# One-neighbour attention and ternary feed-forward on eight cores: picks before biases, first bias by columns, w1 behind one weight piece, a new order on every engine

## The chip, the cores and the metric

One Trainium2 chip, all eight NeuronCores, one launch. Each core computes 256 of the 2048 rows of the output on its own, with no exchange between cores. The metric is the device time of the slowest core in microseconds; a run's time is the median over executions. TensorE, VectorE, ScalarE and GpSimd compute; SyncE issues most DMAs. In rows of the profile they are PE (PEld for its weight loads), DVE, ACT, POOL and SP.

## The reference, cut to what matters

Four graphs of 512 nodes with 512 features. Layer norm of `x` decides which nodes are neighbours, a two-layer graph attention (8 heads of 64) runs on `ctx_512`, its output is added to `x`, and a feed-forward layer with quantized activations (8 bits per row) and ternary weights follows.

```python
e = jax.nn.leaky_relu(attn_self[:, :, None] + attn_neigh[:, None, :], 0.2)
e = e + MASK_VAL * (1.0 - adj)[None, :, :]          # MASK_VAL = -1e10
out = jnp.einsum('hnm,hmo->hno', jax.nn.softmax(e, axis=-1), feat) + b[:, None, :]
h = jax.nn.elu(out)                                  # two such layers
x = x + xattn(ctx_512, layernorm(x), W0, a_self0, a_neigh0, b0, W1, a_self1, a_neigh1, b1)
x = x + bitlinear(silu(bitlinear(layernorm(x), W1)), W2)
# bitlinear: activations rounded to 127 / max|row|, weights to {-1, 0, 1} * mean|W|
```

`adj` is the normalized `x` itself, so the mask is so strong that each node attends to the one neighbour with the largest entry of its row. The kernel computes that case and a proof that it holds; a verdict at the end would start a general version, which isn't run here.

## The kernel before, in words

A core owns two tiles of 128 rows (`OT` = 2) of one graph (`RT` = 4 tiles). The work runs through five engines, each with an order written out by hand at the end of its program (`sync_program` L545, `gpsimd_program` L566, `tensor_program` L653, `scalar_program` L804, `vector_program` L927); semaphores join them. The stages:

*Attention.* The four tiles of `x` arrive first. VectorE finds each row's largest (`largest` L930), ScalarE writes the sign of the difference (`others` L808), TensorE transposes the own tiles' signs (`turn_other` L666) and VectorE turns them into picks (`copy_pick` L940). `two_hops` (L673) multiplies picks by signs in 16 products into two PSUM banks, ScalarE copies each half (`copy_hops` L831), `turn_ctx` (L684) multiplies by the context, ScalarE copies `yT` (L886), and `gat_first` (L692) multiplies by `w0`. The first layer's bias plus 1 had been put into PSUM by `bias_first` (L658), one-row fp32 products of `b_plus` and a row of ones; `exp_first` (L836) on ScalarE and `elu_first` (L952) on VectorE make the ELU in two halves of 512 columns. `gat_second` (L701) multiplies by `w1`, tile 0 then tile 1, onto the second layer's bias (`bias_second` L663); `exp_second`, `elu_second` and `add_attention` (L841, L960, L965) give the sum with `x`.

*Weights.* The two weight matrices (4 MB each) come in nine pieces each (`FF_LOADS`: seven of 512 KB, two of 256 KB). ScalarE and VectorE sum their magnitudes (`sum_piece` L818 and L945; the list `SUMS` L500 says who sums which piece), `weight_total` (L717) adds over partitions on TensorE, and `weight_scale` (L998) makes the scale. Then ScalarE, VectorE and GpSimd round the pieces (`round_piece`; the list `ROUND` L504 says who), and VectorE clips pairs of pieces (`clip` L1011), which frees a group of products.

*Feed-forward.* `centre`, `largest_of_x`, `round_x` (L970 to L989) quantize a tile of `x`; `turn_x` (L724) transposes it, `copy_xT` (L851, L935) copies it, `root` (L616) on GpSimd and `dequant_x` (L992) make its scale. `hidden(t, f)` (L731) is a group of four products of 512 columns, `silus` (L856) the activation of two groups, `hidden_max` and `scale_h` (L1019, L1024) the row's scale, `round_h` (L627, L1030) the rounding, `turn_h` and `copy_hT` (L743, L866, L1040) the transposes, `project` (L750) the output products, in steps of eight that alternate between the tiles, and `result` (L1046) the end. Each tile's result is stored when it is done (tile 0 on SyncE's queue L564, tile 1 on ScalarE's L925).

`keep_clock` (L654) fills TensorE with products on zeros that nobody reads. SyncE's queue holds the loads in this order: four tiles of `x`, context, `w0`, three pieces of the first matrix, four chunks of `w1`, the rest. ScalarE's queue loads the two biases.

## Time and profile before

| | |
|---|---|
| median of 3 runs | 68.78 us (68.57 to 72.3) |
| the profiled execution | 68.86 us, slowest core's span 67.4 us (core 4) |
| spans of the cores | 65.0 to 67.4 us |
| busy: PE, DVE, ACT, POOL | 54.1, 40.0, 40.8, 28.4 us |
| mean granted clock, core 4 | 0.949 |
| HBM read, written | 11.02 MB, 0.52 MB |

Times in rows are microseconds from the start of the core's span, unless marked ns. Busy PE includes the fills. "Granted clock" is the share of full speed that TensorE was given in a stretch. A VectorE or ScalarE instruction overlaps the next by somewhat under 0.1 us.

### The profile page before, as it was taken

The page shows a single profiled execution, that of the slowest core. Times are in us where ns is not written, and L with a number is a line of the kernel's source. Part 1 is how long each engine was busy: PE and PEld are TensorE (multiplying, and loading weights), DVE is VectorE, ACT ScalarE, POOL GpSimd, SP SyncE. Part 2 cuts the span into 40 slices and gives each one's busy share as a digit, 9 for nine tenths or more (in the row PEclk, how much of TensorE's full clock was granted, in tenths as well). Part 3 has the DMA queues.
Part 4 walks back from the last instruction along what each step waited for, and adds up shares of the span by engine and source line. Part 5 has one row for each costly group of instructions (what it writes and reads, how often), then busy time and mean ns, then how long its engine had stood idle before and what let it go on. Part 6 is the DMA issues. An engine that isn't in the chain of part 4 may idle for free.

```text
span 67.4 us, 786 instructions; the slowest of 8 cores (65.0 to 67.4 us)
## 1 busy us (share of the span) xinstructions
PE 54.1 (80%) x224; PEld 26.1 (39%) x228; DVE 40.0 (59%) x81; ACT 40.8 (61%) x66; POOL 28.4 (42%) x52
## 2 busy tenths in 40 slices
PE   0999999999899999999706991699999297999000
PEld 0327653466573444346202330333547063443000
DVE  4061039500019953997899999963689999924400
ACT  2625004874579917999999289939999992000000
POOL 4820399998788400040995000287299200000000
PEclk9999999999999999999999559955999999999999
DMA  0796999899999999999999300000000000000340
GB/s 2 199 287 208 322 288 284 288 340 284 322 357 321 325 370 337 275 301 357 321 346 299 123 5 5 0 0 0 0 0 0 0 0 0 10 0 10 156 173 7
DMA packets 4332, 11.67 MB, mean 173 GB/s; under 512 B 481, under 2 KB 481, under 8 KB 4322
## 3 DMA queue, kind: packets, MB, share of 16 engines
q1 hardware_dynamic: 4176, 11.28, 53.5%
q10 hardware_dynamic: 146, 0.27, 1.0%
q8 instruction: 4, 0.07, 0.4%
q14 instruction: 6, 0.05, 0.4%
HBM read 11.02 MB, written 0.52 MB: 171 GB/s over the span
## 4 chain that ended last, share of the span: by engine, by line
PE 60%; ACT 19%; DVE 6%; issue 5%; POOL 2%; ACTq 0%; DVEq 0%
PE bank_pair L656 14%; PE bank_pair L705 10%; PE bank_pair L759 9%; PE bank_pair L739 7%; PE bank_pair L660 6%; ACT w2q L822 5%; ACT hidden L863 5%; ACT w2q L828 5%; ACT hqT L869 4%; PE bank_pair L678 3%; PE bank_pair L664 3%; PE bank_pair L696 3%; PE bank_pair L688 3%; POOL w1q L624 2%; DVE w1q L1017 2%
## 5 line engine op out<-in xcount | busy, mean ns | idle before, releaser
L656 PE MATMUL bank_pair<-clock_fill 128*128 128x512 bf16 x45 | 14.2, 458 | 1.8 <-DVE clock_fill L1065 1.6
L739 PE MATMUL bank_pair<-w1q,xqT 128*128 128x512 bf16 x32 | 10.7, 504 | 4.6 <-DVE w1q L1017 2.7
L656 PEld LDWEIGHTS bank_pair<-clock_fill 128*128 128x128 bf16 x48 | 5.1, 113 | 7.9 <-issue 3.5
L739 PEld LDWEIGHTS bank_pair<-w1q,xqT 128*128 128x128 bf16 x32 | 3.7, 121 | 11.0 <-issue 7.5
L759 PE MATMUL bank_pair<-w2q,hqT 128*128 128x512 bf16 x31 | 7.2, 379 | 0.4 <-ACT hqT L869 0.4
L705 PE MATMUL bank_pair<-w,hT 128*128 128x512 f32 x16 | 7.0, 592 | 0.0
L811 ACT ACTIVATE other_than_largest<-x_graph,top 128x512 bf16<-128x512 f32 x4 | 2.8, 718 | 6.8 <-DVE top L933 6.8
L822 ACT ACTIVATE w2q<-ff_raw 128x1024 bf16<-128x1024 f32 (+1 forms) x7 | 6.9, 983 | 0.0
L949 DVE TENSOR_REDUCE w_sums<-ff_raw 128x1 f32<-128x1024 f32 (+1 forms) x7 | 6.7, 984 | 0.0
L573 POOL TENSOR_TENSOR hidden<-hidden 128x1024 f32<-128x1024 f32 (+8 forms) x9 | 6.0, 668 | 0.7
L618 POOL TENSOR_SCALAR x_var_eps<-x_sumsq 128x1 f32<-128x1 f32 x2 | 0.4, 190 | 13.3 <-ACT x_squares L848 13.3
L863 ACT ACTIVATE hidden<-bank_pair,x_dequant 128x1024 f32<-128x1024 f32 x4 | 4.3, 1109 | 2.6 <-PE bank_pair L739 2.6
L956 DVE SCALAR_TENSOR_TENSOR elu_exp_first<-elu_exp_first,bank_pair 128x512 f32<-128x512 f32 x2 | 1.4, 686 | 7.3 <-ACT elu_exp_first L838 7.3
L1021 DVE TENSOR_REDUCE h_block_max<-hidden 128x1 f32<-128x1024 f32 x4 | 4.8, 1212 | 1.3 <-ACT hidden L863 1.3
L579 POOL TENSOR_TENSOR hidden<-x_graph 128x2048 f32<-128x2048 f32 x1 | 3.6, 3601 | 4.0 <-DMA x_graph<-in_x 4.0
L624 POOL TENSOR_SCALAR w1q<-ff_raw,w_scale 128x1024 int16<-128x1024 f32 x3 | 4.3, 1445 | 2.0 <-DVE w_scale L1003 2.0
L759 PEld LDWEIGHTS bank_pair<-w2q,hqT 128*128 128x128 bf16 x32 | 3.0, 98 | 4.2 <-DVE w2q L1017 1.1
L705 PEld LDWEIGHTS bank_pair<-w,hT 128*128 128x128 f32 x16 | 3.0, 190 | 3.5 <-issue 3.3
L828 ACT ACTIVATE w1q<-ff_raw,w_scale 128x1024 int16<-128x1024 f32 x4 | 4.2, 1132 | 0.0
L822 ACT ACTIVATE w1q<-ff_raw 128x1024 bf16<-128x1024 f32 x4 | 4.2, 1049 | 0.0
L933 DVE MAX8 top<-x_graph 128x8 f32<-128x512 f32 x4 | 2.7, 688 | 2.4 <-DMA x_graph<-in_x 2.4
L1017 DVE TENSOR_SCALAR w1q<-w1q 128x2048 bf16<-128x2048 int16 x4 | 3.8, 952 | 0.4 <-POOL w1q L624 0.4
(106 smaller groups left out, 89.1 us busy)
## 6 DMA issues: line engine op xcount, KB each, us to landing
ff_raw<-in_ff SPq DMA_DIRECT2D x14, 512.0 KB, 14.8
w<-in_w SPq DMA_DIRECT2D x5, 256.0 KB, 10.6
x_graph<-in_x SPq DMA_DIRECT2D x4, 256.0 KB, 3.5
ff_raw<-in_ff SPq DMA_DIRECT2D x4, 256.0 KB, 15.4
ctx<-in_ctxp SPq DMA_DIRECT2D x1, 266.0 KB, 5.6
out<-result SPq DMA_DIRECT2D x1, 256.0 KB, 2.0
out<-result ACTq DMA_DIRECT2D x1, 256.0 KB, 3.2
b<-in_b ACTq DMA_DIRECT2D x1, 4.0 KB
```

Source lines behind the costliest of these rows:

```text
L573: link(nc.gpsimd.tensor_tensor(rows[:, :, 0:width], rows[:, :, 0:width], rows[:, :, width:2 * width], ALU.add))
L624: nc.gpsimd.tensor_scalar(piece(wqi, i, j), piece(raw, i, j), wscale[:, i:i + 1], 0.0, ALU.mult, ALU.add).then_inc(rounded[i]["pool"], 1)
L656: nc.tensor.matmul(unused, fill[:, 0:P], fill[:], start=True, stop=True)
L705: last = nc.tensor.matmul(ps_g[t], hT[:, c * OWN + t * P:c * OWN + (t + 1) * P], w1[:, c, :], start=False, stop=(c == KD - 1))
L739: last = nc.tensor.matmul(ps_1[t][f], xqT[:, t, kc, :], w1q[:, f, kc, :], start=(kc == 0), stop=(kc == KD - 1))
L759: last = nc.tensor.matmul(ps_out[t], hqT[:, t, kc, :], w2q[:, kc, :], start=(kc == 0), stop=(kc == KF - 1))
L822: nc.scalar.activation(halves(wq, i, first, count), halves(raw, i, first, count), ACT.Abs, accum_out=wsums[:, i, n:n + 1]).then_inc(summed ...
L828: nc.scalar.activation(piece(wqi, i, j), piece(raw, i, j), ACT.Copy, scale=wscale[:, i:i + 1]).then_inc(rounded[i]["act"], 1)
L863: nc.scalar.activation(hid[:, t, first * D:(first + count) * D], src[:, at:at + count * D], ACT.Silu, scale=xdq[:, t:t + 1]).then_inc(silu ...
L949: nc.vector.tensor_reduce(wsums[:, i, n:n + 1], halves(raw, i, first, count), AX.X, ALU.add, apply_absolute_value=True).then_inc(summed[i] ...
L1017: nc.vector.tensor_scalar(wq[i][:, s], wqi[i][:, s], -1.0, 1.0, ALU.max, ALU.min).then_inc(wq_done[i], 1)
L1021: link.add(nc.vector.tensor_reduce(hmx[:, t, n:n + 1], hid[:, t, first * D:(first + count) * D], AX.X, ALU.max, apply_absolute_value=True))
```

## The change

The signs of the own tiles are transposed right behind nine fills. `bias_first` is gone: the first layer's bias comes as four columns of the context load, added by ScalarE in the exponential and by VectorE in the ELU. The ELU's operations run on four chunks of 256 columns, `min(e, 1) - 1` first (`low_first`), then `max(z + b, low)`. `b_plus` becomes 128 rows, zero but for the first, and both `bias_second` come as full-row products before the neighbour products. `two_hops` goes neighbour by neighbour, each behind a wait for its own sign. The hop copies and the copy of `yT` move from ScalarE to VectorE. `w1` is loaded behind one weight piece and not three. The split of sums, roundings and clips changes on all engines; `round_h`, `turn_h` and `copy_hT` work on halves, `dequant_h` moves to GpSimd, and the output products go in groups of four, by order 2, 3, 1, 0, with tile 0 ahead of tile 1. Tile 0's result is stored on ScalarE's queue, tile 1's on SyncE's. The general version isn't changed.

```diff
--- before.py
+++ after.py
...
-    ones_row = sb("ones_row", [1, OWN], FP32)
...
-    b = sb("b", [1, 2 * D], FP32)
-    b_plus = sb("b_plus_1", [1, 2 * D], FP32)
+    b = sb("b", [1, D], FP32)
+    b_plus = sb("b_plus_1", [P, D], FP32)
...
-    ps_0 = bank[4:6]
+    ps_0 = [bank[k][:, 0:OWN] for k in (4, 5, 2, 3)]
...
-    SUMS = [[("dve", 0, 2), ("act", 2, 2), ("act", 4, 2), ("dve", 6, 2), ("dve", 8, 2), ("act", 10, 2), ("act", 12, 2),
-             ("dve", 14, 1), ("dve", 15, 1)],
-            [("act", 0, 2), ("act", 2, 2), ("act", 4, 2), ("dve", 6, 2), ("act", 8, 2), ("act", 10, 2), ("act", 12, 2),
-             ("act", 14, 1), ("dve", 15, 1)]]
-    ROUND = [["dve", "pool", "act", "act", "pool", "act", "pool", "act"],
-             ["act", "act", "act", "dve", "dve", "dve", "pool", "pool"]]
+    B0_COLS = slice(RT * F_IN + 16, RT * F_IN + 16 + KD)
+
+    SUMS = [[("act", 0, 2), ("dve", 2, 2), ("dve", 4, 2), ("act", 6, 2), ("act", 8, 2),
+             ("dve", 10, 2), ("act", 12, 2), ("act", 14, 1), ("dve", 15, 1)],
+            [("dve", 0, 2), ("act", 2, 2), ("act", 4, 2), ("act", 6, 2), ("dve", 8, 2),
+             ("act", 10, 2), ("dve", 12, 2), ("act", 14, 1), ("act", 15, 1)]]
+    ROUND = [{"dve": [0], "pool": [1, 7, 4, 5], "act": [2, 3, 6]},
+             {"dve": [3, 1], "pool": [7, 2], "act": [4, 5, 6, 0]}]
+    CLIP = [[0, 1, 3, 2], [2, 3, 1, 0]]
+    HIDDEN = [[0, 1, 3, 2], [0, 2, 1, 3]]
+    SILU = [[0, 1], [0, 1]]
+    PROJECT = [[2, 3, 1, 0], [2, 3, 1, 0]]
...
         sp.dma_start(ctxp[:], A["ctxp"]).then_inc(ctx_in, 16)
         sp.dma_start(w0[:], A["w0"]).then_inc(w0_in, 16)
-        for n in range(3):
+        for n in range(1):
             load(0, n)
         for c in range(KD):
             sp.dma_start(w1[:, c], A["w1"][c]).then_inc(w1_in[c], 16)
-        for n in range(3, len(FF_LOADS)):
+        for n in range(1, len(FF_LOADS)):
             load(0, n)
         for n in range(len(FF_LOADS)):
             load(1, n)
-        sp.wait_ge(outr[0], 1)
-        sp.dma_start(out_v[:, 0, :], res[:, 0, :]).then_inc(stored[0], 16)
+        sp.wait_ge(outr[1], 1)
+        sp.dma_start(out_v[:, 1, :], res[:, 1, :]).then_inc(stored[1], 16)
 
...
+        def dequant_h():
+            pool.wait_ge(scaled[1], 1)
+            for t in range(OT):
+                pool.wait_ge(hscale[t], 1)
+                nc.gpsimd.tensor_scalar(ham[:, t, 3:4], ham[:, t, 1:2], wdeq[:, 1:2], None,
+                                        ALU.mult).then_inc(dequant_ready, 1)
 
...
         link.add(nc.gpsimd.memset(phalf[:], 0.5))
         graph_squares()
         row_distances()
+        round_piece(0, 1)
+        round_piece(0, 7)
         root(0)
-        round_piece(0, 1)
+        root(1)
         round_piece(0, 4)
-        round_piece(0, 6)
-        root(1)
+        round_piece(0, 5)
         spread_factors()
-        round_h(0)
-        round_piece(1, 6)
+        round_h(0, 1)
         round_piece(1, 7)
+        round_h(0, 0)
+        round_piece(1, 2)
+        dequant_h()
...
-        def bias_first():
-            for c in range(KD):
-                nc.tensor.matmul(ps_0[c // 2][:, c % 2 * OWN:(c % 2 + 1) * OWN], b_plus[:, c * P:(c + 1) * P],
-                                 ones_row[:], start=(c % 2 == 0), stop=False)
-
         def bias_second(t):
-            nc.tensor.matmul(ps_g[t], ones[0:1, :], b_plus[:, D:], start=True, stop=False)
+            nc.tensor.matmul(ps_g[t], ones[:], b_plus[:], start=True, stop=False)
...
-        def two_hops():
-            pe.wait_ge(other_ready, RT)
-            pe.wait_ge(pick_ready, OT)
-            for c in range(RT):
-                for m in range(RT):
+        def two_hops(neighbours, chunks):
+
+            for m in neighbours:
+                pe.wait_ge(other_ready, m + 1)
+                pe.wait_ge(pick_ready, OT)
+                for c in chunks:
                     last = nc.tensor.matmul(ps_hop[c // 2][:, c % 2 * OWN:(c % 2 + 1) * OWN],
                                             other[:, m, c * P:(c + 1) * P], pickT[:, m, :],
-                                            start=(m == 0), stop=(m == RT - 1))
-                if c % 2:
...
+                                            start=(m == 0 and c % 2 == 0), stop=(m == RT - 1 and c % 2 == 1))
...
-            for c in range(KD):
-                last = nc.tensor.matmul(ps_0[c // 2][:, c % 2 * OWN:(c % 2 + 1) * OWN], w0[:, c * P:(c + 1) * P],
-                                        yT[:], start=False, stop=(c % 2 == 1))
-                if c % 2:
-                    last.then_inc(h0_mm, 1)
...
+            nc.tensor.matmul(ps_0[c], w0[:, c * P:(c + 1) * P], yT[:], start=True, stop=True).then_inc(h0_mm, 1)
+
+        def gat_second(t, c):
+            pe.wait_ge(w1_in[c], 16)
+            pe.wait_ge(h0_done[c], 1)
+            last = nc.tensor.matmul(ps_g[t], hT[:, c * OWN + t * P:c * OWN + (t + 1) * P], w1[:, c, :],
+                                    start=False, stop=(c == KD - 1))
...
+        def project(t, f):
+            per = KF // FC
+            pe.wait_ge(wq_done[1], CLIP[1].index(f) + 1)
+            pe.wait_ge(hqT_ready[t][f * per // HK], 1)
+            for kc in range(f * per, (f + 1) * per):
+                last = nc.tensor.matmul(ps_out[t], hqT[:, t, kc, :], w2q[:, kc, :],
+                                        start=(kc == PROJECT[t][0] * per), stop=(kc == (PROJECT[t][-1] + 1) * per - 1))
...
         pe.wait_ge(cols_set, 1)
-        keep_clock(8, bank[3])
-        pe.wait_ge(b_ready, 1)
-        bias_first()
+        keep_clock(9, bank[3])
         pe.wait_ge(consts, 3)
         turn_other(0)
+        keep_clock(2, bank[3])
         turn_other(1)
-        keep_clock(6, bank[3])
-        two_hops()
+        pe.wait_ge(b_ready, 1)
         bias_second(0)
-        turn_ctx()
-        keep_clock(2, bank[1])
-        gat_first()
         bias_second(1)
-        keep_clock(4, bank[1])
-        gat_second(0)
-        gat_second(1)
+        keep_clock(2, bank[3])
+        two_hops(range(2), range(RT))
+        two_hops([2], range(RT))
+        two_hops([3], range(2)).then_inc(hop_mm, 1)
+        two_hops([3], range(2, RT)).then_inc(hop_mm, 1)
+        keep_clock(1, bank[1])
+        turn_ctx(0)
+        turn_ctx(1)
+        keep_clock(1, bank[1])
+        gat_first(0)
+        gat_first(1)
+        gat_first(2)
+        gat_first(3)
+        gat_second(0, 0)
+        gat_second(0, 1)
+        gat_second(0, 2)
+        gat_second(0, 3)
+        for c in range(KD):
+            gat_second(1, c)
+        keep_clock(8, bank[1])
+        weight_total(0)
         proof_rows()
-        keep_clock(8, bank[3])
-        weight_total(0)
         turn_x(0)
         keep_clock(8, bank[3])
         hidden(0, 0)
+        turn_x(1)
         hidden(0, 1)
-        hidden(0, 2)
-        turn_x(1)
         hidden(1, 0)
         hidden(0, 3)
+        hidden(0, 2)
+        hidden(1, 2)
         hidden(1, 1)
-        hidden(1, 2)
         hidden(1, 3)
         weight_total(1)
-        keep_clock(8, bank[1])
-        turn_h(0)
-        keep_clock(4, bank[1])
-        turn_h(1)
-        for j in range(0, NP, 2):
-            for t in range(OT):
-                project(t, range(j, j + 2))
+        turn_h(0, 1)
+        pe.wait_ge(silu[1], 2)
+        keep_clock(6, bank[5])
+        turn_h(0, 0)
+        turn_h(1, 1)
+        project(0, 2)
+        turn_h(1, 0)
+        project(0, 3)
+        project(1, 2)
+        project(0, 1)
+        project(1, 3)
+        project(0, 0)
+        project(1, 1)
+        project(1, 0)
...
-        for t in range(RT):
-            others(t)
+        others(0)
+        others(1)
+        others(2)
+        others(3)
+        act.wait_ge(w0_in, 16)
+        square_norm(norms[:, N_W0:N_W0 + 1], w0[:], 0)
         act.wait_ge(ctx_in, 16)
-        square_norm(ctx_ss[:], ctxp[:, 0:RT * F_IN], 0)
-        square_norm(norms[:, N_B0:N_B0 + 1], ctxp[:, B0_COLS], 1)
-        copy_hops(0)
-        square_norm(norms[:, N_A:N_A + 1], ctxp[:, A_COLS], 2)
-        copy_hops(1)
-        act.wait_ge(w0_in, 16)
-        square_norm(norms[:, N_W0:N_W0 + 1], w0[:], 3)
-        act.wait_ge(yT_mm, 1)
-        nc.scalar.copy(yT[:], ps_y).then_inc(yT_cp, 1)
-        sum_piece(0, 1)
+        square_norm(ctx_ss[:], ctxp[:, 0:RT * F_IN], 1)
         exp_first(0)
         exp_first(1)
-        sum_piece(0, 2)
+        square_norm(norms[:, N_A:N_A + 1], ctxp[:, A_COLS], 2)
+        exp_first(2)
+        exp_first(3)
+        sum_piece(0, 0)
+        square_norm(norms[:, N_B0:N_B0 + 1], ctxp[:, B0_COLS], 3)
         for c in range(KD):
             act.wait_ge(w1_in[c], 16)
         square_norm(norms[:, N_W1:N_W1 + 1], w1[:].rearrange("p c d -> p (c d)"), 4)
         exp_second(0)
-        sum_piece(0, 5)
-        sum_piece(0, 6)
+        sum_piece(0, 3)
+        sum_piece(0, 4)
         square_x(0)
         exp_second(1)
+        sum_piece(0, 6)
+        sum_piece(0, 7)
         act.wait_ge(warmed, 1)
         warm(ACT.Silu)
-        sum_piece(1, 0)
+        square_x(1)
         round_piece(0, 2)
+        copy_xT(0)
         round_piece(0, 3)
-        round_piece(0, 5)
-        round_piece(0, 7)
+        round_piece(0, 6)
+        sum_piece(1, 2)
         sum_piece(1, 1)
-        silus(0, 0, 2)
-        sum_piece(1, 2)
-        sum_piece(1, 4)
-        copy_xT(1)
-        square_x(1)
+        silus(0, 0)
+        sum_piece(1, 3)
+        silus(0, 1)
         sum_piece(1, 5)
-        silus(0, 2, 2)
-        sum_piece(1, 6)
         sum_piece(1, 7)
-        silus(1, 0, 2)
-        silus(1, 2, 2)
+        sum_piece(1, 8)
+        silus(1, 0)
+        silus(1, 1)
+        round_piece(1, 4)
+        round_piece(1, 5)
+        copy_hT(0, 1)
+        round_piece(1, 6)
+        copy_hT(1, 1)
+        copy_hT(1, 0)
         round_piece(1, 0)
-        round_piece(1, 1)
-        round_piece(1, 2)
-        copy_hT(0, 0)
-        copy_hT(0, 1)
-        copy_hT(1, 0)
-        act.wait_ge(outr[1], 1)
-        act.dma_start(out_v[:, 1, :], res[:, 1, :]).then_inc(stored[1], 16)
+        act.wait_ge(outr[0], 1)
+        act.dma_start(out_v[:, 0, :], res[:, 0, :]).then_inc(stored[0], 16)
 
...
-        def elu_first(half):
-
-            dve.wait_ge(e0, half + 1)
-            s = slice(half * D, (half + 1) * D)
-            link(nc.vector.scalar_tensor_tensor(out=E0[:, s], in0=E0[:, s], scalar=1.0, in1=ps_0[half],
-                                                op0=ALU.min, op1=ALU.max))
-            nc.vector.tensor_scalar(hT[:, s], E0[:, s], 1.0, None, ALU.subtract).then_inc(h0_done, 1)
+        def copy_hops(half):
+            dve.wait_ge(hop_mm, half + 1)
+            nc.vector.tensor_scalar(hopT[:, 2 * half:2 * half + 2].rearrange("p c n -> p (c n)"), ps_hop[half],
+                                    1.0, 0.0, ALU.add, ALU.max).then_inc(hop_copied[half], 1)
...
+        def low_first(c):
+
+            dve.wait_ge(e0[c], 1)
+            s = slice(c * OWN, (c + 1) * OWN)
+            nc.vector.tensor_scalar(E0[:, s], E0[:, s], 1.0, -1.0, ALU.min, ALU.add).then_inc(h0_low[c], 1)
+
+        def elu_first(c):
+            dve.wait_ge(h0_low[c], 1)
+            s = slice(c * OWN, (c + 1) * OWN)
+            at = RT * F_IN + 16 + c
+            nc.vector.scalar_tensor_tensor(out=hT[:, s], in0=ps_0[c],
+                                           scalar=ctxp[:, at:at + 1], in1=E0[:, s],
+                                           op0=ALU.add, op1=ALU.max).then_inc(h0_done[c], 1)
...
         nc.vector.memset(ones[:], 1.0)
-        nc.vector.memset(ones_row[:], 1.0)
         nc.vector.memset(neg_one[:], -1.0)
         nc.vector.memset(table[:], 0.0)
         nc.vector.memset(fill[:], 0.0).then_inc(cols_set, 1)
+        nc.vector.memset(b_plus[:], 0.0).then_inc(b_cleared, 1)
         largest(0)
         largest(1)
+        largest(2)
         copy_pick(0)
         copy_pick(1)
-        largest(2)
         largest(3)
-        sum_piece(0, 0)
+        copy_hops(0)
+        copy_hops(1)
+        copy_y()
+        low_first(0)
         elu_first(0)
+        low_first(1)
         elu_first(1)
-        sum_piece(0, 3)
-        sum_piece(0, 4)
+        low_first(2)
+        elu_first(2)
+        low_first(3)
+        elu_first(3)
+        sum_piece(0, 2)
+        sum_piece(0, 1)
         elu_second(0)
         add_attention(0)
         centre(0)
         largest_of_x(0)
-        sum_piece(0, 7)
+        sum_piece(0, 5)
+        elu_second(1)
+        factor_x(0)
+        add_attention(1)
         sum_piece(0, 8)
+        centre(1)
         round_x(0)
         weight_scale(0)
         round_piece(0, 0)
-        copy_xT(0)
-        dequant_x(0)
+        largest_of_x(1)
+        sum_piece(1, 0)
+        factor_x(1)
         clip(0, 0)
-        elu_second(1)
+        round_x(1)
         clip(0, 1)
-        add_attention(1)
-        clip(0, 2)
-        centre(1)
-        largest_of_x(1)
-        round_x(1)
-        hidden_max(0, 0, 0, 2)
-        sum_piece(1, 3)
         clip(0, 3)
         proof()
+        copy_xT(1)
+        dequant_x(0)
         dequant_x(1)
-        sum_piece(1, 8)
-        hidden_max(0, 1, 2, 2)
-        scale_h(0, 2)
+        sum_piece(1, 4)
+        clip(0, 2)
+        hidden_max(0, 0)
+        sum_piece(1, 6)
+        hidden_max(0, 1)
+        scale_h(0)
         weight_scale(1)
-        hidden_max(1, 0, 0, 2)
-        hidden_max(1, 1, 2, 2)
-        scale_h(1, 2)
-        round_h(1)
-        clip(1, 0)
+        hidden_max(1, 0)
+        hidden_max(1, 1)
+        scale_h(1)
+        round_h(1, 1)
+        clip(1, 2)
+        round_h(1, 0)
+        clip(1, 3)
         round_piece(1, 3)
         clip(1, 1)
-        round_piece(1, 4)
-        copy_hT(1, 1)
-        round_piece(1, 5)
-        clip(1, 2)
-        dequant_h()
-        clip(1, 3)
+        round_piece(1, 1)
+        copy_hT(0, 0)
+        clip(1, 0)
         result(0)
         result(1)
...
             "ctxp": np.concatenate([ctx.reshape(RT, P, F_IN).transpose(1, 0, 2).reshape(P, RT * F_IN),
-                                    np.concatenate(a_rows).reshape(P, -1), b_rows[0].reshape(P, -1)], 1),
+                                    np.concatenate(a_rows).reshape(P, -1), b_rows[0].reshape(KD, P).T], 1),
...
```

## Rows read from the trace of the kernel before

**Rows 1.** The chain of waits on core 4: start, length, what.

```profile
5.22 3.71 PE bank_pair L660 x8
...
31.74 0.17 DVE w_scale L1003
...
62.48 0.75 DVE result L1049
```

**Rows 2.** Busy time by stretch, core 4, ending in granted clock, DMA share, GB/s.

```profile
core 4: us, PE busy (x) PEld busy (x) DVE busy (x) ACT busy (x) POOL busy (x), PEclk, DMA share, GB/s
...
32.00:35.40 3.40, 1.30 (x7) 0.39 (x4) 2.97 (x6) 3.40 (x6) 3.39 (x3) 1.00 0.97 333
35.40:38.90 3.50, 2.93 (x9) 1.06 (x10) 3.43 (x7) 2.11 (x4) 0.90 (x1) 0.73 0.58 201
...
49.00:52.50 3.50, 3.45 (x28) 1.86 (x26) 3.25 (x9) 3.50 (x5) 3.40 (x3) 1.00 0.00 0
```

**Rows 3.** VectorE's timeline, core 4: start, length, what.

```profile
33.79 1.54 DVE L1017 TENSOR_SCALAR w1q<-w1q 128x2048 bf16<-128x2048 int16 x1 [0.39 <-POOL w1q L624]
...
37.38 0.68 DVE L1017 TENSOR_SCALAR w1q<-w1q 128x2048 bf16<-128x2048 int16 x1
...
52.25 0.17 DVE L1028 RECIPROCAL h_absmax<-h_absmax 128x1 f32<-128x1 f32 x1
```

**Rows 4.** TensorE's timeline, core 4.

```profile
1.62 3.59 PE L656 MATMUL bank_pair<-clock_fill 128*128 128x512 bf16 x8 [1.62 <-DVE clock_fill L1065]
...
8.86 1.03 PE L669 MATMUL bank_pair<-ident_bf,other_than_largest 128*128 128x128 bf16 x8
...
12.44 2.22 PE L678 MATMUL bank_pair<-pickT,other_than_largest 128*128 128x256 bf16 x16
...
22.01 7.03 PE L705 MATMUL bank_pair<-w,hT 128*128 128x512 f32 x16
```

**Rows 5.** TensorE's timeline, core 6.

```profile
5.14 2.08 PE L660 MATMUL bank_pair<-ones_row,b_plus 1*128 1x256 f32 x8
...
10.44 1.92 PE L678 MATMUL bank_pair<-pickT,other_than_largest 128*128 128x256 bf16 x16 [1.36 <-ACT other_than_largest L811]
```

**Rows 6.** The chain of waits on core 6.

```profile
29.44 0.17 DVE w_scale L1003
```

**Rows 7.** Groups by line and form, core 4: count, busy us, mean ns, idle before.

```profile
L822 ACT ACTIVATE w1q<-ff_raw 128x1024 bf16<-128x1024 f32 x4 | 4.2, 1049 | 0.0
L863 ACT ACTIVATE hidden<-bank_pair,x_dequant 128x1024 f32<-128x1024 f32 x4 | 4.3, 1109 | 2.6 <-PE bank_pair L739 2.6
L816 ACT ACTIVATE hidden<-w 128x2048 f32<-128x2048 f32 x1 | 1.9, 1897 | 0.0
L949 DVE TENSOR_REDUCE w_sums<-ff_raw 128x1 f32<-128x1024 f32 x4 | 4.8, 1213 | 0.0
L956 DVE SCALAR_TENSOR_TENSOR elu_exp_first<-elu_exp_first,bank_pair 128x512 f32<-128x512 f32 x2 | 1.4, 686 | 7.3 <-ACT elu_exp_first L838 7.3
L989 DVE TENSOR_SCALAR x_rounded<-x_centred,x_factor 128x512 f16<-128x512 f32 x2 | 1.0, 488 | 0.1
L937 DVE TENSOR_SCALAR xqT<-bank_pair 128x512 bf16<-128x512 f16 x1 | 0.4, 417 | 0.0
L1008 DVE TENSOR_SCALAR w1q<-ff_raw,w_scale 128x1024 int16<-128x1024 f32 x1 | 0.8, 752 | 0.0
L619 POOL TENSOR_TENSOR x_rstd<-x_var_eps,neg_half 128x1 f32<-128x1 f32 x2 | 1.1, 560 | 0.2
```

**Rows 8.** From issue to landing: `w1`'s four loads; the piece issued at 11.51.

```profile
DMA to landing us min/median/max: 10.3/10.6/10.8
...
DMA to landing us min/median/max: 14.3/14.3/14.3
```

**Rows 9.** GpSimd's roundings of the first matrix: ns min, median, max.

```profile
L624 POOL TENSOR_SCALAR w1q<-ff_raw,w_scale x3: 1116/1547/1673, 32.0 to 34.8; 128x1024 int16<-128x1024 f32 x3
```

**Rows 10.** The two stores of the result: KB, us from issue to landing.

```profile
out<-result SPq DMA_DIRECT2D x1, 256.0 KB, 2.0
out<-result ACTq DMA_DIRECT2D x1, 256.0 KB, 3.2
```

183 lines of the change are left out of this document (94 added, 89 removed).

## The prediction

> **What bounds the kernel now.** I read the chain of waits first, because every core does the same work and only the end of the slowest core counts. [rows 1] give three marks on core 4: four one-row bias products hold TensorE for 3.71 us early; the first matrix's scale is ready at 31.74 + 0.17 = 31.9 us, call that moment S; the last result ends at 62.48 + 0.75 = 63.23 us, and behind it there is only the store. Next come the windows [rows 2], which say that no engine bounds the whole: TensorE is busy 1.30 of 3.40 us right behind S and 3.45 of 3.50 us at 49 to 52.5, while ScalarE is full in both. So there are three stages with different limits: up to S the attention chain, TensorE handing to ScalarE and VectorE and back; from S to the second tile's quantization scale (52.25 + 0.17 = 52.4 us [rows 3], call it H) the order of ScalarE, VectorE and GpSimd; from H on the output products. S to H is 20.5 us, H to the last result 10.8 us.
>
> The third view is TensorE's timeline. On core 4 eight fill products take 3.59 us, 0.43 us for 512 columns, the 1.2 GHz level, and 16 neighbour products end at 12.44 + 2.22 = 14.66 us; the layer-two products run from 22.01 to 29.04 us [rows 4]. Core 6 is a natural experiment: there the eight bias passes took 2.08 us and not 3.7, so its clock was at 2.4 GHz by then, its neighbour products ended at 12.36 us [rows 5], and its scale was ready at 29.61 us [rows 6]: 2.3 us earlier at both marks. An early front reaches S undiminished.
>
> **The change part by part. Front.** Nine fills end at 1.62 + 9 x 0.43 = 5.5 us. The picks of tile 0 (four transposes, about 0.1 us each), two fills (0.85) and the picks of tile 1 end at 7.2 us; the first-layer bias passes are gone. Then come both layer-two biases as four full-row passes of 512 columns: 0.44 us each at 2.4 GHz (7.03 / 16, [rows 4]), 0.85 at 1.2 GHz (twice a fill), so 1.8 to 3.4 us. I take 3.0, near the slow end, because the slowest core decides and only core 6 had the fast clock so early. Two fills at 0.22 follow, then the 16 neighbour products at core 6's 1.92 us: they end at 7.2 + 3.0 + 0.4 + 1.9 = 12.5 us, call it T (14.66 before; 11.3 at the fast end). The fourth tile's maximum and sign, 0.7 us each behind a pick copy that ends near 7.9, are done by 9.5 and hidden by the bias passes; without that cover they would cost nothing before 10.6. The copy, sign and clear that the bias waits for sit on engines idle until about 3.7 us, and cost nothing.
>
> The hop copies move from ScalarE to VectorE. No row has this form: the bounds are 0.42 us (16-bit source in PSUM) and 0.69 us (fp32 source in PSUM) [rows 7]; I take 0.69, as the source is fp32. Below these it cannot fall, as both rows process as many columns. The Trainium skill ("VectorE: DVE Perf Modes", section "Mode 2x_2P — use both read ports for one tensor", written there with a multiplication sign) says that PSUM has one read port for VectorE, so an fp32 source there gets no double rate. By that rule the sum is as taken; by the cheaper row T to S would be 0.27 us shorter.
>
> From T: second copy to T+1.15 (the first one runs before it), its two products 1.0, the small copy 0.4, four layer-one products 2.0 and gaps: T+4.8. The first chunk's exponential, minimum and maximum (estimates of 0.47, 0.28 and 0.42, half the columns of forms in [rows 7]) run under the remaining layer-one products, so the layer-two products start at T+4.9 and end at T+11.9 = 24.4 us, against 29.04. They lose two one-row biases, a fill and the wait for whole halves. The chain then leaves TensorE. ScalarE is busy with the first sum (1.05) and w1's norm (1.90 and its read-out) until 21.2 us, then the exponential to 21.9. VectorE does maximum, addition, centring and largest of tile 0 (0.49 to 0.69 each), one sum (1.21), the same three of tile 1 and a half sum: sums done at 28.2, rounding of tile 0 and the scale's three small steps: S = 29.8; with a dozen handovers 30.0. That is 1.9 us earlier; TensorE's 4.6 us are not passed on, because tile 1's 2 us now stand before S.
>
> The w1 loads move ahead of two weight pieces. Before, they landed 10.3 to 10.8 us after issues at 5.3 to 7.4, so by 18.1 [rows 8]; they are wanted at T+4.9 = 17.4 to 20.0, so the move gains 0.1 us at most here and guards the early case. The two pieces behind them land by 18.1 us, and VectorE comes to them at about 19.5. The last piece of the first matrix still lands at 11.51 + 14.3 = 25.8 us [rows 8], below the 28.2 at which its sum is through; so landing is no bound.
>
> **S to H.** ScalarE: three roundings (1.04 apart), copy of tile 0's transpose, two sums: free at S+5.9. VectorE: round 0.75, largest 0.69, sum 1.15, factor 0.35, then clip at 2.95. In the trace a clip took 1.54 us beside GpSimd's rounding and 0.68 alone [rows 3]; GpSimd's three rounds took 1.12, 1.55 and 1.67 us [rows 9]. So I let these operations take turns: clip to 3.6, x's second rounding, two clips, interrupted by GpSimd's two root computations (0.56 and a smaller step each, 1.5 in all), to 6.4; proof 0.75; transpose copy and first dequantization to 7.95. The first Silu starts at S+8.0; before it was S+7.1: this step loses 0.9. GpSimd's fourth round ends at 1.8 + 1.15 + 1.5 + 2.2 plus turns = S+9.3, the last clip at 10.0, its products at 11.1, the second Silu at 12.3, ScalarE's sums at 14.6, the last Silus at 15.7 and 16.7 (1.11 and less, [rows 7]). VectorE's last maximum (1.21) and three small steps: H = S+18.5; I take 18.6. That is 1.9 us less than 20.5; the gain is that the transposed x of tile 1 no longer waits behind ScalarE's sums, and that ScalarE has three roundings and not four. H = 48.6.
>
> The added wait of the fills for both Silus of tile 1 has the transposes of h and all output products queued behind it; it ends at H-1.95, while GpSimd's second half of tile 0's rounding ends at H-1.0, so it costs nothing; without that cover the six fills cost 1.3.
>
> **H to the end.** The products are 32 x 0.22 = 6.9 us in either kernel. Now: rounding half 0.7, its transposes, clip at H+1.35, first group ends at H+2.3. ScalarE still has seven operations of about 1 us behind its last Silu (six before). Group (0,1) waits for VectorE's copy of tile 0's first half, which stands behind two half roundings, three clips and two weight rounds: H+5.75. Five groups of 0.87 follow: 10.2, plus 0.85 for the result: H+11.05 = 59.65. Before 10.8: a loss of 0.25. Putting tile 0's products ahead brings its store forward by 1.7 us, and the last store is alone on SyncE's queue: 2.0 us to landing there against 3.2 for the last one now, on ScalarE's [rows 10]; 0 to 1.1 gained, I take 0.5.
>
> **Sum.** The profiled execution: 67.4 - 1.9 - 1.9 + 0.25 - 0.5 = 63.35 us span. It took 68.86 us, 1.46 above its span, and the median of the runs is 68.78, so no correction: 64.8 us.
>
> **The rivals.** (a) *Clock up early* (0.20): the bias passes run at 2.4 GHz as on core 6 [rows 5], T = 11.3, everything 1.2 earlier: 63.6. For it: no one-row pass stands between the fills any more. Against: seven of eight cores were slow at that place.
>
> (b) *Half clock in the hidden layer* (0.20). TensorE now idles about 2 us before the weight total and again from the fills to S+3.7. Before, after 2.2 us of such idling, the granted clock of the next stretch was 0.73 [rows 2], the 1.2 GHz level for half of it. If it falls during the four groups behind the last clip, they take 1.76 and not 0.88 us each, 3.5 more, of which ScalarE's sums hide half: H 1.75 later, 66.5. The Trainium skill ("TensorE: Matmul & The Clock Gate", section "Why this matters for your kernels") warns of idle gaps between bursts of products for this reason; by that rule this case has the better odds, by the rows core 6 and core 4 fell at other places than S+10.
>
> (c) *No gain before S* (0.12): the sums and w1's norm, in order on ScalarE and VectorE, eat the front's gain; S stays at 31.9: 66.7. Against: core 6.
>
> (d) *Slower* (0.06): TensorE idles 2.4 us, but for eight transposes, before the fills at H-1.95. If it then stays at 1.2 GHz to the end, the last five groups cost 0.86 more each: +4.3, 69.1. It decides once 4.6 of the five are slow (4.0 us to lose). Against: before the output products the clock read 1.00 through 1.3 us of idling [rows 2].
>
> That w1's move does nothing is part of the forecast.
>
> **How the numbers follow.** Forecast 0.42, the rest as above. A measurement tells about 2%, 1.4 us, so faster is below 67.4. Forecast and (a) are faster (0.42 + 0.20, less 0.01); of (b) and (c), together 0.32, I put 0.09 within 2%, where both meet (64.8 + 1.75 + 1.9 = 68.4), and the rest, 0.23, faster; of (d) 0.05 slower, 0.01 within; 0.01 of the forecast falls within. Faster 0.84, same 0.11, slower 0.05. Range: (a) with its copies at the cheap row and the store's full 1.1 gives 62.7; (c) with half a microsecond of small things 67.2. I take 62.6 to 67.5.
>
> **What would show it.** Right: neighbour products end near 12.5, layer-two products near 24.4, scale at 30.0, first Silu 8 us later, second tile's scale at 48.6, output products stalled once behind a copy of h, last result near 59.7. Wrong: scale at 31.9 or later; a granted clock below 0.9 after S+10; VectorE's clips beside GpSimd longer than 1.5 us on average.

## The result and the profile after

The changed kernel takes 62.83 us (62.15 to 63.89), the kernel before beside it 68.87: a ratio of 0.910, 95% interval [0.900, 0.920]. The forecast was 64.8, range 62.6 to 67.5, so the sign and the range held, and the time came out 2.0 us below the forecast. The profiled execution took 62.85 us with a span of 61.5 on its slowest core, again core 4; the other spans are 60.2 to 61.3.

The page of the kernel after: busy time by engine, and TensorE's granted clock in 40 slices.

```profile
PE 44.6 (73%) x205; PEld 21.4 (35%) x209; DVE 41.8 (68%) x86; ACT 39.0 (63%) x65; POOL 33.3 (54%) x56
...
PEclk9999999999999999999657999999999999999996
```

The chain of waits on core 4 after, whose marks answer to [rows 1]: start, length, what.

```profile
10.31 0.61 SPq L562
10.96 16.51 DMA ff_raw<-in_ff
27.49 0.69 DVE w_sums L985
...
29.27 0.18 DVE w_scale L1063
29.53 2.77 POOL w1q L637 x2
32.39 0.51 POOL x_var_eps L631
32.97 0.90 POOL x_rstd L632
33.97 0.54 POOL x_var_eps L631
34.58 0.55 POOL x_rstd L632
35.12 2.22 POOL w1q L637 x2
37.44 0.70 DVE w1q L1074
...
39.42 1.11 ACT hidden L899
...
51.99 0.61 DVE hqT L1097
52.74 2.53 PE bank_pair L773 x11
55.32 1.90 PE bank_pair L773 x8
57.33 0.75 DVE result L1104
```

Here the whole of the changed kernel is seen at once. The attention is no longer in the chain before S: the load of the last piece of the first matrix is, with SyncE's issues ahead of it. S is 29.44 us (31.9 before). From S to the last clip the chain is GpSimd's: two roundings, the two root computations, two roundings. H is 46.81 (52.4). One stall behind VectorE's copy of h stands in the output products, and the last result ends at 58.08 (63.23).

TensorE's timeline on core 4 after, against [rows 4].

```profile
1.38 4.02 PE L681 MATMUL bank_pair<-clock_fill 128*128 128x512 bf16 x9 [1.38 <-DVE clock_fill L1119]
...
6.77 1.94 PE L684 MATMUL bank_pair<-b_plus,ones 128*128 128x512 f32 x4
...
8.98 1.91 PE L699 MATMUL bank_pair<-pickT,other_than_largest 128*128 128x256 bf16 x16
...
16.36 7.11 PE L721 MATMUL bank_pair<-w,hT 128*128 128x512 f32 x16 [0.28 <-DVE hT L1007]
23.30 1.89 PE L681 MATMUL bank_pair<-clock_fill 128*128 128x512 bf16 x8
28.33 0.36 PE L740 MATMUL bank_pair<-w_sums,ones 128*128 128x9 f32 x2 [3.13 <-DVE w_sums L985]
...
52.74 4.48 PE L773 MATMUL bank_pair<-w2q,hqT 128*128 128x512 bf16 x19 [0.87 <-DVE hqT L1097]
```

The four bias passes take 1.94 us, the 2.4 GHz pace of core 6 before and not the 1.2 GHz of the others, and the neighbour products end at 10.89 us (14.66 before). On all eight cores they now end between 10.33 and 11.14; before, seven cores had 14.65 to 15.23. TensorE finishes the layer-two products at 23.47 and then, but for eight fills, waits 3.13 us for VectorE's sums: it is far ahead of what sets S.

The busy time by stretch on core 4 after, as in [rows 2].

```profile
28.30:33.00 4.70, 3.77 (x18) 1.69 (x20) 4.56 (x12) 4.69 (x8) 3.30 (x4) 0.64 1.05 336
33.00:37.40 4.40, 4.01 (x20) 1.60 (x20) 4.17 (x13) 4.31 (x7) 4.23 (x6) 1.00 0.91 323
...
46.80:52.70 5.90, 3.94 (x31) 1.99 (x28) 5.76 (x10) 5.00 (x6) 3.13 (x3) 1.00 0.00 0
```

After the 3.13 us of waiting the granted clock is 0.64, but the slow products are mostly fills, and it is back at 1.00 when the hidden groups begin at 33.0. In the stretch behind H, VectorE is the fullest engine, at 5.76 of 5.90 us, and the stall of the output products behind it is in this stretch.

VectorE on core 4 after: the sums that wait for loads, and the first clips (against [rows 3]).

```profile
19.29 2.35 DVE L985 TENSOR_REDUCE w_sums<-ff_raw 128x1 f32<-128x1024 f32 x2 [0.83 <-DMA ff_raw<-in_ff]
...
27.49 0.69 DVE L985 TENSOR_REDUCE w_sums<-ff_raw 128x1 f32<-128x512 f32 x1 [0.60 <-DMA ff_raw<-in_ff]
...
32.12 0.73 DVE L1074 TENSOR_SCALAR w1q<-w1q 128x2048 bf16<-128x2048 int16 x1
...
33.16 1.28 DVE L1074 TENSOR_SCALAR w1q<-w1q 128x2048 bf16<-128x2048 int16 x2
```

The hop copies by line and form on core 4 after, the form that [rows 7] did not have; and the two stores, against [rows 10].

```profile
L990 DVE TENSOR_SCALAR two_hopsT<-bank_pair 128x512 f32<-128x512 f32 x2 | 1.3, 686 | 2.0 <-PE bank_pair L699 2.0
...
out<-result ACTq DMA_DIRECT2D x1, 256.0 KB, 2.1
out<-result SPq DMA_DIRECT2D x1, 256.0 KB, 3.4
```

### The profile page after: what moved, and what is told of

Same layout as the page of the kernel before. It is cut to its first block, busy times and chain, and to the rows that moved or that the text cites. A ratio compares the mean times of both kernels' runs of the same rounds, so it can differ in the third digit from the quotient of the medians.

```text
span 61.5 us, 755 instructions; the slowest of 8 cores (60.2 to 61.5 us)
## 1 busy us (share of the span) xinstructions
PE 44.6 (73%) x205; PEld 21.4 (35%) x209; DVE 41.8 (68%) x86; ACT 39.0 (63%) x65; POOL 33.3 (54%) x56
## 4 chain that ended last, share of the span: by engine, by line
DMA 27%; DVE 19%; SPq 15%; POOL 12%; PE 10%; issue 6%; ACT 5%; DVEq 0%; ACTq 0%
DMA ff_raw<-in_ff 27%; POOL w1q L637 8%; SPq L562 8%; PE bank_pair L773 7%; DVE h_block_max L1078 4%; SPq L571 3%; DVE w2q L1074 3%; ACT w2q L854 3%; SPq L565 3%; POOL x_rstd L632 2%; DVE w2q L1068 2%; ACT hidden L899 2%; POOL x_var_eps L631 2%; PE bank_pair L758 2%; DVE result L1104 1%
## 5 line engine op out<-in xcount | busy, mean ns | idle before, releaser
L681 PE MATMUL bank_pair<-clock_fill 128*128 128x512 bf16 x34 | 11.7, 487 | 2.0 <-DVE clock_fill L1119 1.4
L758 PE MATMUL bank_pair<-w1q,xqT 128*128 128x512 bf16 x32 | 7.6, 379 | 2.2 <-DVE w1q L1074 1.8
L985 DVE TENSOR_REDUCE w_sums<-ff_raw 128x1 f32<-128x1024 f32 (+1 forms) x7 | 7.9, 1136 | 1.4 <-DMA ff_raw<-in_ff 1.4
L681 PEld LDWEIGHTS bank_pair<-clock_fill 128*128 128x128 bf16 x37 | 4.0, 116 | 7.8 <-issue 4.4
L854 ACT ACTIVATE w1q<-ff_raw 128x1024 bf16<-128x1024 f32 (+1 forms) x5 | 4.8, 966 | 1.3 <-DMA ff_raw<-in_ff 1.3
L854 ACT ACTIVATE w2q<-ff_raw 128x1024 bf16<-128x1024 f32 (+1 forms) x6 | 5.4, 900 | 0.0
L758 PEld LDWEIGHTS bank_pair<-w1q,xqT 128*128 128x128 bf16 x32 | 2.9, 97 | 6.4 <-issue 2.7
L860 ACT ACTIVATE w2q<-ff_raw,w_scale 128x1024 int16<-128x1024 f32 x4 | 4.5, 1141 | 0.0
L875 ACT ACTIVATE elu_exp_first<-bank_pair,ctx 128x256 f32<-128x256 f32 x4 | 1.7, 470 | 3.4 <-PE bank_pair L716 3.4
L1104 DVE SCALAR_TENSOR_TENSOR result<-bank_pair,h_absmax,x_after_attention 128x512 f32<-128x512 f32 x2 | 1.5, 751 | 3.4 <-remote 2.4
```

The source lines that it names most:

```text
L681: nc.tensor.matmul(unused, fill[:, 0:P], fill[:], start=True, stop=True)
L758: last = nc.tensor.matmul(ps_1[t][f], xqT[:, t, kc, :], w1q[:, f, kc, :], start=(kc == 0), stop=(kc == KD - 1))
L854: nc.scalar.activation(halves(wq, i, first, count), halves(raw, i, first, count), ACT.Abs, accum_out=wsums[:, i, n:n + 1]).then_inc(summed ...
L860: nc.scalar.activation(piece(wqi, i, j), piece(raw, i, j), ACT.Copy, scale=wscale[:, i:i + 1]).then_inc(rounded[i]["act"], 1)
L985: nc.vector.tensor_reduce(wsums[:, i, n:n + 1], halves(raw, i, first, count), AX.X, ALU.add, apply_absolute_value=True).then_inc(summed[i] ...
```

## The experiments

All are edits of the changed kernel, and times stand beside its 62.83 us. "Before" took 68.5 to 68.6 us beside them. T, S and H are as in the prediction.

**w1 behind three pieces again.**

```diff
-        for n in range(1):
+        for n in range(3):
...
-        for n in range(1, len(FF_LOADS)):
+        for n in range(3, len(FF_LOADS)):
```

> The changed kernel with the w1 chunks behind three weight pieces again, nothing else. My theory: the end is set by the landing of the first matrix's last piece (25.8 to 27.5 us on the eight cores) plus 2.0 us to the first scale; w1 then lands at 18 to 19 us instead of 14.7 to 15.8, its norm on ScalarE starts up to 1 us later, and of that about 0.4 us reach the scale: 63.2 us, within 1 us of the changed kernel's 62.83. Rival: the move of w1 carries a good part of the gain, because layer two would wait for it: 64.5 us or more, layer-two products ending after 25 us.

Measured 63.17 us, ratio to before 0.922 [0.913, 0.930]. `w1` lands at 17.9 to 18.4 us and not 14.7 to 15.8, the layer-two products begin at 16.2 to 16.9 and end by 24.0 as before the edit, and S is 27.9 to 28.5. The move gains nothing that can be measured, as forecast.

**One-row products for the second layer's biases, at the new place.**

```diff
-            nc.tensor.matmul(ps_g[t], ones[:], b_plus[:], start=True, stop=False)
+            nc.tensor.matmul(ps_g[t], ones[0:1, :], b_plus[0:1, :], start=True, stop=False)
```

> The changed kernel with the second layer's two biases as one-row products again, at their new place. My theory: TensorE's fast clock (from 4.1 to 6.9 us in the changed kernel) comes from the fills and picks ahead of the biases; the one-row passes cost 0.53 us each and not 0.44, so the neighbour products end 0.3 to 0.4 us later and the scale, bound by the landing, not at all: 62.8 us. Rival: the full-row form is what keeps the clock up; then the neighbour products end past 12.3 us as they did before, and the time is 64 us or more.

Measured 64.49 us, 0.940 [0.930, 0.950]: my theory fell. Core 6 became the slowest. Its TensorE's timeline and two of its stretches:

```profile
7.00 2.71 PE L684 MATMUL bank_pair<-b_plus,ones 1*128 1x512 f32 x4
...
10.48 3.62 PE L699 MATMUL bank_pair<-pickT,other_than_largest 128*128 128x256 bf16 x16
```

```profile
3.50:8.00 4.50, 3.76 (x18) 1.52 (x17) 2.61 (x5) 1.87 (x3) 0.09 (x3) 1.00 0.94 201
8.00:11.00 3.00, 3.00 (x8) 0.82 (x7) 0.73 (x2) 1.77 (x5) 2.85 (x1) 0.52 1.00 327
```

The granted clock had risen at 4.70 us and fell to half at 8.12, while the four one-row passes ran; TensorE had idled for 0.7 us since the rise. The 16 neighbour products then took 3.62 us where they take 1.91. Core 1 shows the same at 7.96, after 0.3 us of idling. T is 14.09 and 12.24 on these two, S 31.10 and 29.28; the others have T 10.3 to 11.4 and kept the clock through the same passes, core 2 with 0.9 us of idling. With full rows no core lost it at this place. So the full-row form is part of the gain; why two cores of eight fell and the others didn't stays open.

**The first layer's one-row passes back ahead of the picks, into a bank that nobody reads.**

```diff
-        keep_clock(9, bank[3])
+        keep_clock(8, bank[3])
+        pe.wait_ge(b_ready, 1)
+        for c in range(KD):
+            nc.tensor.matmul(bank[3][:, 0:OWN], b_plus[0:1, c * P:(c + 1) * P], b_plus[0:1, 0:OWN], start=True, stop=True)
```

> The changed kernel with eight fills and then eight one-row passes of 256 columns into an unused bank ahead of the picks, where the first layer's bias stood; their result is read by nobody. My theory: the passes take 3.4 us at 1.2 GHz, the clock rises only after them, the neighbour products end at 14 to 16 us instead of 10.3 to 11.1, and the scale is set by the attention chain again, 17.7 us behind: 32 to 33 us; time 66 to 67.5 us. Rival: the landing hides the front; the scale stays below 29.5 and the time below 63.8 us.

Measured 67.21 us, 0.979 [0.969, 0.989]: 4.4 us more, about three quarters of the change's gain. On cores 3, 4, 5 and 7 the clock now rises at 13.2 to 14.0 us, as in the kernel before; on 0, 1, 2 and 6 at 4.5 to 5.1. TensorE's timeline of core 4 and of core 6 of this one execution:

```profile
4.90 3.78 PE L782 MATMUL bank_pair<-b_plus 1*128 1x256 f32 x8
...
10.29 3.38 PE L684 MATMUL bank_pair<-b_plus,ones 128*128 128x512 f32 x4
```

```profile
4.79 1.99 PE L782 MATMUL bank_pair<-b_plus 1*128 1x256 f32 x8
...
7.60 1.94 PE L684 MATMUL bank_pair<-b_plus,ones 128*128 128x512 f32 x4
```

The same instructions at two clocks: 3.78 against 1.99, and 0.85 against 0.49 us a full-row pass. The slow cores have T 15.84 to 16.23 and S 17.0 later, 32.9 to 33.3. On the fast ones the clock had risen before the one-row passes or in their first 0.2 us, and stayed up. They have T 11.6 to 11.9, a microsecond later than in the changed kernel, and S 28.8 to 29.1, which is T+17.0 to T+17.5: loads add 0 to 0.5 us there, and 0.4 to 1.5 in the changed kernel.

**Eight fills at the start and not nine.**

```diff
-        keep_clock(9, bank[3])
+        keep_clock(8, bank[3])
```

> The changed kernel with eight fills at the start and not nine, so as many as the kernel before, but still no one-row product ahead of the neighbour products. Theory: the one-row bias products held the clock down in the kernel before, not the number of fills or the place of the picks; so the granted clock is full at 4 to 7 us on all eight cores here too, and the neighbour products end at 10 to 11 us (a fill shorter). Rival: the ninth fill decides; then some cores rise only at 11 us or later and their neighbour products end at 12 us or later.

Measured 63.27 us in one run. The clock rises at 4.5 to 6.2 us on seven cores and at 9.65 on core 5, whose neighbour products end at 12.61; the others have 10.44 to 10.91. So it is mostly the one-row passes, not the number of fills; but with eight fills one core was late, which none of the 72 cores in the nine profiles with nine fills and no one-row product was (4.0 to 7.2 us). One core in one run doesn't settle whether the ninth fill makes that difference.

**The last two pieces of the first matrix one load later.**

```diff
-        for n in range(1, len(FF_LOADS)):
+        for n in range(1, len(FF_LOADS) - 2):
             load(0, n)
-        for n in range(len(FF_LOADS)):
+        load(1, 0)
+        for n in range(len(FF_LOADS) - 2, len(FF_LOADS)):
+            load(0, n)
+        for n in range(1, len(FF_LOADS)):
             load(1, n)
```

> The changed kernel with the second matrix's first piece (512 KB) loaded ahead of the first matrix's last two. My theory: the last piece lands 1.5 us later (512 KB at some 340 GB/s) and everything behind moves with it: scale 1.5 us later, 64.3 us. Rival: the orders of ScalarE and VectorE set the scale, and the landing only fills a gap of 0.6 us: under 0.9 us later at the scale, 63.6 us or less.

Measured 64.43 us, 0.935 [0.925, 0.945]. The last piece lands at 27.2 to 29.0 us, 1.8 later in the mean over the cores, and S is 29.1 to 31.0, 1.6 later. A load that is later moves S and the time on every core, so none has much to spare. In the changed kernel itself VectorE clearly waits for the last piece on cores 4 and 6 only (0.60 and 0.94 us).

**Output products that alternate between the tiles.** Order (tile, group): (0,2) (1,2) (0,3) (1,3) (0,1) (1,1) (0,0) (1,0).

```diff
         project(0, 2)
         turn_h(1, 0)
-        project(0, 3)
         project(1, 2)
-        project(0, 1)
+        project(0, 3)
         project(1, 3)
-        project(0, 0)
+        project(0, 1)
         project(1, 1)
+        project(0, 0)
         project(1, 0)
```

> The changed kernel with the output products alternating between the tiles as before: groups (0,2) (1,2) (0,3) (1,3) (0,1) (1,1) (0,0) (1,0). My theory: putting tile 0 ahead left TensorE waiting 0.87 us for VectorE's copy of tile 0's first half, because only three groups stand ahead of the one that needs it; here four do, so four and not five follow the copy, the last product ends 0.9 to 1.0 us earlier (10.4 to 10.5 us behind the second tile's scale and not 11.3 with the result), and the last store still takes 3.0 to 3.5 us: 61.9 us. Rival: tile 0's early store is what counts, and with both stores within 1 us of each other the last one lands later: 63.0 us or more.

Measured 62.69 us, 0.919 [0.912, 0.925]. The stall of 0.87 us is gone, and H to the last result is 10.4 to 10.6 us on every core and not 11.3. But the two stores are now within 0.9 us of each other, and the second takes 3.5 to 4.8 us. Stores of core 1:

```profile
out<-result ACTq DMA_DIRECT2D x1, 256.0 KB, 2.2
out<-result SPq DMA_DIRECT2D x1, 256.0 KB, 4.8
```

Both expectations were half right: the stall is worth 0.85 us at the result, and the store gives most of it back.

**GpSimd's first root ahead of its roundings,** VectorE's third clip ahead of a sum of the second matrix.

```diff
+        root(0)
         round_piece(0, 1)
         round_piece(0, 7)
-        root(0)
         root(1)
...
-        sum_piece(1, 4)
         clip(0, 2)
+        sum_piece(1, 4)
```

> The changed kernel with GpSimd's root of tile 0 ahead of its roundings, where GpSimd was idle, and VectorE's clip of group 2 ahead of the sum before it. My theory: from the first scale on, GpSimd's queue (two roundings, two roots, two roundings) ends last at 7.9 us behind the scale and holds the clip, the second Silu and everything of ScalarE behind it; GpSimd gives way to VectorE there and not the other way round. One root less takes 1.4 us from it, the second Silu starts 8.6 us behind the scale and not 10.0, the second tile's scale 16.0 and not 17.4: 61.4 us. Rival: ScalarE's own work is the bound from the scale on, its 1.45 us of idling being hidden elsewhere: within 0.4 us of the changed kernel's 62.83.

Measured 61.99 us, 0.907 [0.901, 0.913]. H is S+16.48 and not S+17.38 on most cores: 0.9 of the 1.4 us expected. (On core 5, whose clock was at half from 29.1 to 36.0 us, it is S+17.66.) GpSimd's timeline on core 4 says where the rest stayed:

```profile
28.40 2.77 POOL L637 TENSOR_SCALAR w1q<-ff_raw,w_scale 128x1024 int16<-128x1024 f32 x2 [3.68 <-DVE w_scale L1063]
31.25 0.51 POOL L631 TENSOR_SCALAR x_var_eps<-x_sumsq 128x1 f32<-128x1 f32 x1
31.84 0.90 POOL L632 TENSOR_TENSOR x_rstd<-x_var_eps,neg_half 128x1 f32<-128x1 f32 x1
32.50 2.80 POOL L637 TENSOR_SCALAR w1q<-ff_raw,w_scale 128x1024 int16<-128x1024 f32 x2
```

The roots between the roundings take 1.25 us and not 2.73, but the last two roundings take 2.80 and not 2.22: the first of them, now beside VectorE's clips, takes 1.71 us and not 1.12, the second 1.12 as before. The tail from H is about 0.4 us longer.

**The transposed x of tile 1 copied by ScalarE,** behind its sum that follows the first Silu, much as it stood in the kernel before.

```diff
         sum_piece(1, 3)
+        copy_xT(1)
         silus(0, 1)
...
-        copy_xT(1)
         dequant_x(0)
```

(The first block is ScalarE's program, the second VectorE's.)

> The changed kernel with tile 1's transposed x copied by ScalarE behind its first Silu and a sum, about where it stood before, and not by VectorE. My theory: this wait was the largest part of what the change gained between the two scales; the products of group (1,0) and all behind them wait for the copy at 38.4 us, the second Silu starts 1.8 us later than 10.0 us behind the scale, and the time is 64.6 us. Rival: the gain there came from tile 1's attention being done ahead of the scale and from one rounding less on ScalarE; the copy's place costs under 0.6 us: 63.4 us or less.

Measured 66.95 us (65.74 to 68.14), 0.980 [0.972, 0.988], 2.3 more than expected; the profiled execution is the one of 65.74. The copy ends at S+8.8 where VectorE's ended at S+6.0. On cores 1 and 4 the second Silu is then at S+11.7 and H at S+19.1, the expected 1.7 later. On the six others the clock falls as well. TensorE's wait for the copy on core 0, in its timeline, and three stretches:

```profile
36.99 5.31 PE L758 MATMUL bank_pair<-w1q,xqT 128*128 128x512 bf16 x16 [3.13 <-ACT xqT L890]
```

```profile
33.00:36.60 3.60, 0.86 (x4) 0.20 (x2) 3.06 (x11) 3.40 (x7) 3.41 (x6) 1.00 1.00 346
36.60:40.00 3.40, 3.01 (x11) 1.20 (x12) 2.55 (x3) 0.34 (x1) 2.26 (x6) 0.76 0.24 89
40.00:44.00 4.00, 4.00 (x15) 1.47 (x13) 1.62 (x4) 2.88 (x6) 0.00 (x0) 0.78 0.00 0
```

TensorE is busy for 0.86 of 3.60 us and idle for 3.13 at a stretch (0.36 at this place on core 4 of the changed kernel), the hidden groups that follow get a granted clock of 0.76 and 0.78, and H is S+20.3 to S+20.8. Cores 1 and 4 idled 3.12 and 3.01 us at this place and kept the clock, so the length of the gap alone doesn't tell which core loses it.

**Both orders together:** the root edits, one copy of h earlier, and output products (0,2) (0,3) (1,2) (1,3) (0,1) (0,0) (1,1) (1,0).

```diff
-        project(0, 1)
         project(1, 3)
+        project(0, 1)
...
-        round_piece(1, 1)
         copy_hT(0, 0)
+        round_piece(1, 1)
```

> The edit of the run with the root ahead, and in the tail VectorE's copy of tile 0's first half one step earlier and group (1,3) ahead of (0,1), so that TensorE has work while it waits. My theory: 1.4 us from the first and 1.15 us from the second, which add: the second tile's scale 16.0 us behind the first, the last result 10.1 us behind that: 60.3 us. Rival: the two hit the same limit (ScalarE's roundings of the second matrix), and together give no more than 1.6 us: 61.2 us or more.

Measured 60.91 us (60.42 to 62.79), 0.885 [0.879, 0.892], which lies below the changed kernel's interval. H is S+16.48, the last result H+10.7. At these marks the gains add, 0.9 and 0.6 us, and the time comes out between the two expectations; the last store takes 2.8 to 4.3 us.

**The last store in two halves on two queues,** on the changed kernel and on the one with both orders.

```diff
-        sp.dma_start(out_v[:, 1, :], res[:, 1, :]).then_inc(stored[1], 16)
+        sp.dma_start(out_v[:, 1, 0:D // 2], res[:, 1, 0:D // 2]).then_inc(stored[1], 16)
...
+        act.wait_ge(outr[1], 1)
+        act.dma_start(out_v[:, 1, D // 2:], res[:, 1, D // 2:]).then_inc(stored[1], 16)
```

> The changed kernel with the second tile's result stored in two column halves of 128 KB, one on SyncE's queue, one on ScalarE's. In the changed kernel the last store took 3.4 us from issue to landing on core 4 and the first one, 1.7 us ahead of it, 2.1. Theory: the last store's time is that of its bytes and packets, two halves on two queues land together in about the 2.1 us of the shorter one or less: 1 us gained, 61.8 us. Rival: the time is that of the same 16 DMA engines and of eight cores storing at once, whichever queue issues it: nothing gained, 62.8 us; both halves land 3.2 to 3.6 us after issue, and more packets of 1 KB may make it longer, 63.3 us.

> The kernel with both orders changed (GpSimd's root first, one copy of h earlier, output products in another order; it took 60.9 us), with the second tile's result stored in two column halves on two queues. There the last store took 2.8 to 4.3 us. Theory of bytes: about 1 us gained, 59.9 us. Rival, shared DMA engines: 60.9 us or a little longer.

Measured 63.44 us, 0.923 [0.919, 0.927], and 62.04 us, 0.895 [0.887, 0.903]: no gain, if anything a loss. The stores of core 0 of the first:

```profile
out<-result ACTq DMA_DIRECT2D x1, 256.0 KB, 2.1
out<-result SPq DMA_DIRECT2D x1, 128.0 KB, 2.1
out<-result ACTq DMA_DIRECT2D x1, 128.0 KB, 3.8
```

The two halves are issued together and count on one semaphore, and this view gives the first 16 of its 32 counts to SyncE's half. So it shows only that half of the counts are there after 1.9 to 2.1 us on the eight cores and the last one after 2.9 to 3.9. By the DMA records of the first run the last packets of the two halves end within 0.3 us of each other on every core: both are late. Half the bytes saved nothing; the theory of bytes fell.

The trace says where the time goes. In all eleven profiles with whole stores, the kernel before among them, 13 to 15 of the last store's 16 counts arrive within 2.2 us of its issue (13 within 2.02 on core 4 of the changed kernel), and the other one to three come later (2.42, 3.26 and 3.39 us). Packets of the two queues that the page calls "instruction", 8 or 16 KB in 0.3 to 1.9 us each, move on the same core during every one of these stores. Of the first stores, 24 had no such packet in their first 2 us, and none of these had a late count. That is a coincidence in time and not shown as the cause: no run takes those packets away.

## Why the prediction was right, and where its steps missed

The forecast span of 63.35 us came out at 61.5. By its own terms on core 4: S -0.56, S to H -1.22, H to the last result +0.22, result to end -0.28; together -1.84.

**The front: the size of one term missed.** I priced the four bias passes at 3.0 us, near the 1.2 GHz end; they took 1.94, and T came at 10.89 and not 12.5. That is the mechanism of rival (a), the clock up early, but on all eight cores and not on one, to which I had given 0.20. What I had seen and not trusted: "no one-row pass stands between the fills any more". The runs show the weight of that: with the passes back four cores were at 1.2 GHz until 13 us again and the time rose to 67.2; with one-row second biases two cores lost the clock that they had. The hop copies took 0.69 us each, the value taken for an fp32 source in PSUM. By the page of the Trainium skill that the prediction named there ("VectorE: DVE Perf Modes", section "Mode 2×_2P — use both read ports for one tensor") the price was to be that, and the trace agrees.

**"Landing is no bound": this step failed.** T was 1.6 us early, and VectorE's last sum still ended at 28.18 us, as forecast (28.2), because two errors cancelled. The piece that VectorE comes to first did not land by 18.1 but at 19.3 (0.83 us of waiting), and the last one, forecast for 25.8 from [rows 8], landed at 27.47 on core 4, 16.5 us behind its issue and not 14.3 (0.60 us more). Where T is late nothing waits for loads, and S is T+17.0 (the slow cores of the run with the passes back); core 4 has T+18.5. So loads ate 1.5 us there. Core 6 waited for its last piece too (landed at 26.9, S 28.87); on the six others VectorE came to the last piece within 0.5 us of its landing at 25.8 to 26.4, and S is T+17.4 to T+17.9. My mistake was to take core 4's landing before, the earliest of the eight (25.8 to 26.9), for the one to expect. This is also why rival (a)'s 1.2 us did not reach S in full. The smaller rest, 0.5 us, is that the chain behind T took 17.0 and not the 17.5 that I had summed.

**S to H: the order was right, the price of taking turns was not.** S+8.0 was forecast for the first Silu, S+10.0 for the end of the last clip, 12.3 for the end of the second Silu, S+18.6 for H; measured S+6.4, 8.7, 11.1 and 17.4. The chain is the forecast one, GpSimd's four roundings with two roots between, then clip, products, Silu. VectorE and GpSimd do take turns in the rows, but I let VectorE wait, and here it was mostly GpSimd. GpSimd's roundings, as in [rows 9]:

```profile
L637 POOL TENSOR_SCALAR w1q<-ff_raw,w_scale x4: 1115/1118/1678, 29.5 to 36.2; 128x1024 int16<-128x1024 f32 x4
```

Only the first is slow, 1.68 us: it starts at 29.53, behind VectorE's own rounding, which started at 29.46 and took the usual 0.75. VectorE's clips were hardly held up, 0.73 us for one and 0.64 for each of two. GpSimd's first root started behind a clip, and its two steps took 0.50 and 0.90 us, against 0.19 and 0.57 in the kernel before. There GpSimd was already rounding when the clip started at 33.79, and the clip took 1.54 us [rows 3]. In the run with the root first, a rounding that started behind a clip took 1.71 us, the clips still 0.64. So in these rows the operation that starts second waits for about what is left of the other. The first Silu did still wait for VectorE, for its dequantization, which ends 0.04 us before it; in the run that takes the transposed copy from VectorE it came at S+6.1.

**H to the end: right, but the store's term by luck.** One stall for VectorE's copy of h: forecast H+5.75 for the copy, measured H+5.8; five groups behind it; last result H+11.27 against 11.05. Alternating tiles removed exactly this stall. From the last result to the end it is 0.75 us less than in the kernel before (4.17 there, 3.42 now; 0.5 taken, 0 to 1.1 bound), but the store itself did not get quicker. The issues of the last store, of core 4 before and after:

```profile
63.26 0.38 ACTq L925 DMA_DIRECT2D out<-result  x1
```

```profile
58.11 0.35 SPq L577 DMA_DIRECT2D out<-result  x1
```

The first landed 3.2 us later, at 66.44, the second 3.4 us later, at 61.50: SyncE's queue is not the quick one, and the longer store is the last one in both kernels. What went is the 0.95 us from the landing to the end of the span, 67.40 (0.3 to 1.2 on the eight cores), now 0.04. The kernel before waits for this store on ScalarE, whose wait is its last instruction; the changed kernel waits on SyncE, which I had not priced. No run separates the two waits.

**w1's move** gains nothing, as forecast. **Rival (b)**, half clock in the hidden layer, did not come: the fall behind the wait for the weight total is over when the hidden groups begin. It was near. With w1 late, core 4 was at half from 29.1 to 35.9 us, and its H came at S+17.62 and not S+17.38. With the transposed x late, some 3 us of idling cost six cores the clock. The Trainium skill's warning of idle gaps between bursts of products ("TensorE: Matmul & The Clock Gate", section "Why this matters for your kernels") agrees with that run on six of eight cores (3.13 us of idling, then 0.76 on core 0); it decided nothing in the changed kernel itself. **Rival (c)**, no gain before S, did not come: S is 2.5 us earlier, though a part of the front's gain went to loads. **Rival (d)** did not come; the clock was 1.00 from H to the last product on core 4. But one of my signs of being wrong, a granted clock below 0.9 after S+10, did show on three cores: on 5, 6 and 7 the clock fell to half at 43.7 to 45.0 us, some S+15.4 to S+16.2, for 3.4 us. It cost nothing that the marks show: H is S+17.38 and the last result H+11.26 or H+11.27 there as well.

## What to carry to other kernels

Read a mark's bound on every core before calling a transfer hidden: the piece whose landing looked a comfortable 2.4 us early on one core became the bound on two cores as soon as the front moved, and its landing varied by 1.7 us between cores. Where one core of the kernel before shows the better behaviour, ask what the change removes of the difference on the others, and give that its full weight. And look at what a store or a copy gives back before counting a gain at the last result: here the alternating order won 0.85 us at the result and almost nothing at the end. When a term comes out as forecast, see that the row it stands for moved: the store's did not.

## What the runs showed of the hardware that was not expected

The clock fell to half at 7.96 and 8.12 us on two cores while one-row products ran, with TensorE idle for only 0.3 and 0.7 us since the clock had risen; six cores kept it through the same products. Where no one-row product was left, it rose at 4.1 to 6.9 us on all eight cores of the changed kernel (before: 13.1 to 14.3 us on seven). Of a rounding on GpSimd and a rounding or clip on VectorE that overlap, the one that started second took longer (1.68 to 1.71 us and not 1.12, or 1.54 and not 0.68). The last store of the program took 2.8 to 4.8 us, on either queue and also at half the bytes, because one to three of its 16 counts came late; the one 1.7 us ahead of it took 2.1 on core 4 of the changed kernel.
